# Packed loads on two issue queues, a tap-by-tap convolution and a step size chain by halves in a four-layer kernel

## What was changed

- Seven small inputs come as one array, `pack`, with one load. The identity and the two attention weights come as another, `eyeqk`. That one and the two halves of the convolution filter are issued by ScalarE; SyncE issues the rest, with batches 1 to 3 of the context and of x in one load each, and four of the five large weights behind the first store of B and C.
- `w_conv` works on two taps at a time, and `conv` runs tap by tap instead of channel half by channel half.
- For batch 0 the step size chain runs by halves of the channels (`pieces`). Its logarithm gets a buffer of its own, and the positive part becomes a call by itself (`relu_dt`).
- The first two `drive` products of batch 0 move from GpSimd to VectorE.
- The orders of all five engines are new.

```diff
 NG, NZ, NBC = 3, 2, 2
+NPACK = D + 3 * T + T * XR + T * NST + 2
...
-sm_qk 0, sm_qk 1, sm_energy 0, sm_energy 1, conv 0, sm_turn 0, sm_turn 1, xdbl 0, sm_qk 2, dt_rows 0,
-sm_energy 2, conv 1, skip 0, xdbl 1, sm_qk 3, sm_turn 2, sm_energy 3, ysum 0 0, ysum 0 1, weight_sums 0,
...
+conv 0, sm_qk 0, xdbl 0, sm_energy 0, dt_rows 0, sm_qk 1, conv 1, sm_energy 1, xdbl 1, skip 0, sm_turn 0,
+dt_rows 1, sm_qk 2, sm_energy 2, ysum 0 0, sm_turn 1, sm_turn 2, sm_qk 3, ysum 0 1, ysum 0 2, ysum 0 3,
+weight_sums 0, weight_sums 1, ysum 0 4, ysum 0 5, sm_energy 3, conv 2, weight_means 0, ysum 0 6, ysum 0 7,
+sm_turn 3, weight_means 2, weight_means 1, xdbl 2, turn_y 0, dt_rows 2, skip 1, ysum 1 0, ysum 1 1, turn_q1 0,
...
-sm_bias 0, sm_bias 1, sm_exp 0, sm_exp 1, silu_u 0, sm_copy 0, exp_a, copy_xd 0, sm_bias 2, exp_dt 0,
-sm_copy 1, sm_exp 2, ln_dt 0, silu_u 1, decay 0 0, decay 0 1, weight_abs 0, copy_xd 1, weight_abs 1, decay 0 2,
-decay 0 3, sm_bias 3, sm_copy 2, weight_abs 2, weight_abs 3, weight_abs 4, decay 0 4, decay 0 5, exp_dt 1,
...
+silu_u 0, sm_bias 0, copy_xd 0, exp_a, relu_dt 0, exp_dt 0, sm_exp 0, sm_bias 1, ln_dt 0, silu_u 1, decay 0 0,
+copy_xd 1, sm_copy 0, decay 0 1, sm_bias 2, exp_dt 1, decay 0 2, weight_abs 0, decay 0 3, sm_exp 1, sm_exp 2,
+weight_abs 1, relu_dt 1, sm_copy 1, decay 0 4, decay 0 5, weight_abs 2, sm_bias 3, weight_abs 3, sm_copy 2,
+weight_abs 4, decay 0 6, decay 0 7, ln_dt 1, weight_sign 3, sm_exp 3, decay 1 0, decay 1 1, weight_sign 4,
...
-w_conv, eye_bf16, diag_d, sm_max 0, sm_max 1, sm_norm 0, sm_norm 1, z_stats 0, sm_max 2, z_stats 1, a_neg,
-lost 0, softplus 0, sm_norm 2, dt_u 0, scan 0 0, scan 0 1, read_out 0 0, read_out 0 1, scan 0 2, scan 0 3,
-sm_max 3, z_stats 2, read_out 0 2, weight_scales 0, read_out 0 3, weight_scales 1, scan 0 4, read_out 0 4,
...
+w_conv, z_stats 0, z_stats 1, z_stats 2, a_neg, sm_max 0, z_stats 3, diag_d, eye_bf16, lost 0, sm_norm 0,
+sm_max 1, softplus 0, dt_u 0, drive 0 0, drive 0 1, scan 0 0, read_out 0 0, scan 0 1, read_out 0 1, sm_max 2,
+scan 0 2, read_out 0 2, scan 0 3, sm_norm 1, lost 1, sm_norm 2, read_out 0 3, scan 0 4, read_out 0 4, scan 0 5,
+read_out 0 5, weight_scales 0, weight_scales 1, scan 0 6, scan 0 7, sm_max 3, softplus 1, dt_u 1, read_out 0 6,
+read_out 0 7, weight_center 0, sm_norm 3, scan 1 0, read_out 1 0, scan 1 1, gate_y 0, read_out 1 1,
...
-root_z 0, one_plus 0, root_z 1, residue 0, mean_z 0, drive 0 0, drive 0 1, drive 0 2, drive 0 3, pair 0 0,
-pair 0 1, drive 0 4, drive 0 5, drive 0 6, pair 0 2, weight_round 0, pair 0 3, weight_round 3, weight_round 4,
...
+root_z 0, mean_z 0, one_plus 0, root_z 1, mean_z 1, root_z 2, residue 0, drive 0 2, drive 0 3, drive 0 4,
+one_plus 1, pair 0 0, pair 0 1, drive 0 5, pair 0 2, drive 0 6, residue 1, drive 0 7, pair 0 3, pair 0 4,
+pair 0 5, weight_round 0, weight_round 3, weight_round 4, mean_z 2, drive 1 0, pair 0 6, pair 0 7, drive 1 1,
...
-load_ctx 0, load_qk, load_ctx 2, load_ctx 1, load_eye, load_conv, load_small, load_weight 0, load_x 3,
-load_had, load_weight 2, load_ctx 3, load_weight 1, load_x 0, load_weight 3, load_x 1, store_bc 0, load_c 0 0,
-load_b 0 0, load_b 0 1, load_b 0 2, store_bc 1, load_b 0 3, load_x 2, load_c 0 1, load_weight 4, load_c 0 2,
...
+load_pack, load_ctx0, load_weight 0, load_x0, load_ctx, load_dtw, load_x, load_had, store_bc 0, load_c 0 1,
+load_b 0 0, load_b 0 1, load_c 0 0, load_b 0 2, load_weight 2, load_weight 1, store_bc 1, load_c 0 2,
+load_b 0 3, load_weight 4, load_weight 3, load_b 1 1, load_c 1 0, load_b 1 0, load_c 0 3, load_c 1 1,
+load_b 1 3, load_b 1 2, store_bc 2, load_c 1 3, load_c 1 2, load_c 2 0, load_b 2 0, load_b 2 1, load_c 2 1,
...
+        PACK = sb("PACK", [P, NPACK])
+        INW = PACK[:, 0:D]
+        VEC = PACK[:, D:D + 3 * T].rearrange("p (i t) -> p i t", i=3)
+        XPW = PACK[:, D + 6:D + 6 + T * XR].rearrange("p (t r) -> p t r", t=T)
+        ALOG = PACK[:, D + 86:D + 86 + T * NST].rearrange("p (t n) -> p t n", t=T)
+        BQK = PACK[:, NPACK - 2:NPACK]
+        EYEQK = sb("EYEQK", [P, 3, P])
+        EYE = EYEQK[:, 0, :]
+        WQK = EYEQK[:, 1:3, :]
         WCONV = sb("WCONV", [P, TAPS, D])
...
-        LNB = WB
+        LNB = sb("LNB", [P, T, L])
...
+        def pieces(b):
+
+            return [(0, 1), (1, 2)] if b == 0 else [(0, 2)]
...
+        def wait_drives(eng, n):
+
+            if n > GV:
+                eng.wait_ge(s_g, n - GV)
+            else:
+                eng.wait_ge(s_gv, n)
...
+            def load_pack():
+                sync.dma_start(PACK[:, :], pack).then_inc(d_pack, 16)
+
+            def load_ctx0():
+                sync.dma_start(CT[:, 0, TAPS - 1:], ctxT[:, 0, :]).then_inc(d_ctx0, 16)
...
-                for c in range(T):
-                    for k in range(TAPS):
-                        mm = pe.matmul(PB[:, c * L:(c + 1) * L], WCONV[:, k, c * P:(c + 1) * P],
-                                       CT[:, b, k:k + L], start=(k == 0), stop=(k == TAPS - 1))
+                    pe.wait_ge(s_ax, 2 * b)
+                for k in range(TAPS):
+                    pe.wait_ge(s_wconv, k // 2 + 1)
+                    for c in range(T):
+                        mm = pe.matmul(PB[:, c * L:(c + 1) * L], WCONV[:, k, c * P:(c + 1) * P], CT[:, b, k:k + L],
...
             def exp_dt(b):
+                act.wait_ge(d_pack, 16)
                 act.wait_ge(s_dtp, b + 1)
-                act.wait_ge(d_vec, 48)
                 if b > 0:
-                    act.wait_ge(s_lost, b)
-                    act.wait_ge(s_dt, b)
-                for c in range(T):
-                    act.activation(EB[:, c, :], PB[:, c * L:(c + 1) * L], ACT.Abs,
-                                   bias=VEC[:, 1, c:c + 1]).then_inc(s_ax, 1)
+                    act.wait_ge(s_lost, 2 * b)
+                for lo, hi in pieces(b):
+                    for c in range(lo, hi):
+                        act.activation(EB[:, c, :], PB[:, c * L:(c + 1) * L], ACT.Abs,
+                                       bias=VEC[:, 1, c:c + 1]).then_inc(s_ax, 1)
+                    act.wait_ge(s_ax, 2 * b + hi)
+                    act.activation(EB[:, lo:hi, :], EB[:, lo:hi, :], ACT.Exp, scale=-1.0).then_inc(s_e, hi - lo)
+
+            def relu_dt(b):
+                act.wait_ge(d_pack, 16)
+                act.wait_ge(s_dtp, b + 1)
+                if b > 0:
+                    act.wait_ge(s_dt, 2 * b)
                 for c in range(T):
                     act.activation(RELU[:, c, :], PB[:, c * L:(c + 1) * L], ACT.Relu,
                                    bias=VEC[:, 1, c:c + 1]).then_inc(s_relu, 1)
-                act.wait_ge(s_ax, 2 * (b + 1))
-                act.activation(EB[:, :, :], EB[:, :, :], ACT.Exp, scale=-1.0).then_inc(s_e, 1)
 
             def ln_dt(b):
-                act.wait_ge(s_lost, b + 1)
-                act.activation(LNB[:, :, :], WB[:, :, :], ACT.Ln).then_inc(s_ln, 1)
+                if b > 0:
+                    act.wait_ge(s_dt, 2 * b)
+                for lo, hi in pieces(b):
+                    act.wait_ge(s_w1e, 2 * b + hi)
+                    act.activation(LNB[:, lo:hi, :], WB[:, lo:hi, :], ACT.Ln).then_inc(s_ln, hi - lo)
...
+            for i in range(2):
+                act.dma_start(CW[:, 2 * i:2 * i + 2, :], convw[2 * i:2 * i + 2, :].partition_broadcast(P))\
+                    .then_inc(d_cw[i], 16)
+            act.dma_start(EYEQK[:, :, :], eyeqk).then_inc(d_eyeqk, 16)
...
             def w_conv():
-                dve.wait_ge(d_in, 16)
-                dve.wait_ge(d_cw, 16)
-                dve.tensor_tensor(WCONV[:, :, :], CW, INW[:, :].unsqueeze(1).to_broadcast([P, TAPS, D]),
-                                  ALU.mult).then_inc(s_wconv, 1)
+                dve.wait_ge(d_pack, 16)
+                for i in range(2):
+                    dve.wait_ge(d_cw[i], 16)
+                    dve.tensor_tensor(WCONV[:, 2 * i:2 * i + 2, :], CW[:, 2 * i:2 * i + 2, :],
+                                      INW.unsqueeze(1).to_broadcast([P, 2, D]), ALU.mult).then_inc(s_wconv, 1)
...
-                dve.wait_ge(s_ln, b + 1)
-                dve.wait_ge(s_res, b + 1)
                 if b > 1:
                     dve.wait_ge(s_da, STEPS * (b - 1))
-                    dve.wait_ge(s_dtu, b - 1)
-                dve.tensor_tensor(DT[:, b % 2, :, :], LNB[:, :, :], RELU[:, :, :], ALU.add).then_inc(s_dt, 1)
+                    dve.wait_ge(s_dtu, 2 * (b - 1))
+                for lo, hi in pieces(b):
+                    dve.wait_ge(s_ln, 2 * b + hi)
+                    dve.wait_ge(s_res, 2 * b + hi)
+                    dve.tensor_tensor(DT[:, b % 2, lo:hi, :], LNB[:, lo:hi, :], RELU[:, lo:hi, :], ALU.add)\
+                        .then_inc(s_dt, hi - lo)
 
             def dt_u(b):
-                dve.wait_ge(s_dt, b + 1)
                 dve.wait_ge(s_u, 2 * (b + 1))
                 if b > 1:
-                    dve.wait_ge(s_g, STEPS * (b - 1))
```

(107 more changed lines are left out.)

208 lines of the change are left out of this document (78 added, 130 removed).

## The program it belongs to

```python
# layer 1, inside: L = 256 positions, 256 channels, 16 states, 4 taps
x = einsum('bld,ed->bel', ctx, in_proj_w)
x = silu(conv(x, conv_w, 4 taps, per channel) + conv_b)
dt_low, Bm, Cm = split(einsum('bdl,ed->bel', x, x_proj_w), [8, 8 + 16])
dt = softplus(einsum('brl,dr->bdl', dt_low, dt_proj_w) + dt_proj_b)
A = -exp(A_log)
def step(state, (d, b, c, u)):                # over the positions
    dA = exp(d[..., None] * A)
    state = state * dA + (d * u)[..., None] * b[:, None, :]
    return state, einsum('bdn,bn->bd', state, c)
y = (scan(step) + D * x) * silu(layernorm(x_in))
# the four layers
x = x + layer1(ctx, layernorm(x))
x = x + gated_hadamard_ffn(layernorm(x))      # 256 -> 1024 -> 256, int8 rows, ternary weights
x = x + (layernorm(x) @ softmax(q(ctx) @ k(ctx)^T))
x = x + quantized_gelu_ffn(layernorm(x))      # 256 -> 1024 -> 256, ternary weights
```

## Where the time went without the edit

| what | value |
|---|---|
| time, median of 3 runs | 340.82 us (339.84 to 341.97) |
| profiled execution | 340.7 us, span 338.9 us |
| PE busy | 251.3 us (74%) |
| DVE busy | 261.3 us (77%) |
| ACT busy | 204.9 us (60%) |
| POOL busy | 194.8 us (57%) |
| chain that ended last | PE 34%, issue 17%, DVE 16%, POOL 16%, DMA 9%, ACT 7% |

### Profiler output for the unedited kernel

One profiled execution on the slowest core, in us unless ns is written; L12 is line 12 of the kernel. 1 busy time (PEld: TensorE's weight loads), 2 busy tenths in 40 slices (PEclk: granted clock), 3 DMA queues, 4 the chain that ended last, 5 costly groups with the idle time before them and its releaser, 6 DMA issues.

```text
span 338.9 us, 3866 instructions
## 1 busy us (share of the span) xinstructions
PE 251.3 (74%) x1052; PEld 168.0 (50%) x1052; DVE 261.3 (77%) x473; ACT 204.9 (60%) x377; POOL 194.8 (57%) x157
## 2 busy tenths in 40 slices
PE   4884075866677676868778786757896988799896
PEld 3662054543325553446456653513585743487565
DVE  0523997997457888998788989897798978887655
ACT  2788868995365857674528775573674722715270
POOL 0016999844569566983889657675993551210222
PEclk9999565996587979989999979795699999999999
DMA  5885282300041005042204034300042000000000
GB/s 152 297 345 187 89 311 70 124 0 1 3 120 69 0 0 187 17 148 85 77 0 131 0 119 146 126 0 1 0 102 103 0 2 0 0 31 3 15 3 31
DMA packets 9734, 26.21 MB, mean 77 GB/s; under 512 B 2024, under 2 KB 4208, under 8 KB 9072
## 3 DMA queue, kind: packets, MB, share of 16 engines
q1 hardware_dynamic: 9712, 25.96, 23.0%
HBM read 24.78 MB, written 1.18 MB: 77 GB/s over the span
## 4 chain that ended last, share of the span: by engine, by line
PE 34%; issue 17%; DVE 16%; POOL 16%; DMA 9%; ACT 7%; SPq 1%; DVEq 0%; POOLq 0%; ACTq 0%
POOL G L1288 7%; DMA BS<-bc 5%; POOL PR L1298 5%; PE R L701 4%; PE R L584 4%; PE R L608 3%; PE R L445 3%; PE Y L481 3%; DVE Z L1011 3%; DVE HP L1001 2%; DMA bc<-XD 2%; DMA CS<-bc 2%; ACT HP L773 2%; PE R L498 1%; ACT SG L819 1%
## 5 line engine op out<-in xcount | busy, mean ns | idle before, releaser
L1288 POOL TENSOR_TENSOR G<-BS,DTU 128x1024 f32<-128x1024 f32 x32 | 74.9, 2352 | 11.5 <-DVE DTU L934 4.7
L1001 DVE TENSOR_TENSOR_SCAN HP<-HP,G 128x1024 f32<-128x1024 f32 x32 | 73.0, 2289 | 4.6 <-POOL G L1288 3.4
L1298 POOL TENSOR_TENSOR PR<-Z 128x512 f32<-128x512 f32 x32 | 41.2, 1294 | 23.7 <-DVE Z L1011 14.7
L773 ACT ACTIVATE HP<-DT,ANEG 128x255 f32<-128x255 f32 x128 | 53.0, 460 | 0.1
L481 PE MATMUL Y<-PR,EYE 128*128 128x256 f32 x128 | 40.7, 457 | 8.1 <-POOL PR L1298 8.1
L1011 DVE TENSOR_TENSOR Z<-CS,HP 128x1024 f32<-128x1024 f32 x32 | 38.5, 1215 | 1.9 <-issue 1.5
L481 PEld LDWEIGHTS Y<-PR,EYE 128*128 128x128 f32 x128 | 28.2, 232 | 18.3 <-POOL PR L1298 12.1
L1267 POOL TENSOR_TENSOR RS<-VE,MHALF 128x2 f32<-128x2 f32 (+1 forms) x15 | 10.1, 675 | 37.7 <-DVE VE L1035 36.3
L675 PE MATMUL R<-WFC,X3T 128*128 128x512 f32 x52 | 25.5, 612 | 6.8 <-ACT HG L867 4.9
L608 PE MATMUL R<-HAD,XTS 128*128 128x256 f32 x112 | 27.9, 404 | 1.4 <-ACT XTS L826 1.4
L701 PE MATMUL R<-WPR,HT 128*128 128x256 f32 x112 | 25.8, 383 | 3.1 <-DVE XO L1229 3.1
(11 more groups left out here) (217 smaller groups left out, 566.6 us busy)
## 6 DMA issues: line engine op xcount, KB each, us to landing
CS<-bc SPq DMA_DIRECT2D x16, 512.0 KB, 4.1
BS<-bc SPq DMA_DIRECT2D x16, 512.0 KB, 4.6
XM<-in_wgate SPq DMA_DIRECT2D x1, 1024.0 KB, 5.1
X<-in_x SPq DMA_DIRECT2D x4, 256.0 KB, 8.3
HG<-in_wdown SPq DMA_DIRECT2D x1, 1024.0 KB, 8.6
HA<-in_wup SPq DMA_DIRECT2D x1, 1024.0 KB, 10.2
WFC<-in_wfc SPq DMA_DIRECT2D x1, 1024.0 KB, 12.3
WPR<-in_wproj SPq DMA_DIRECT2D x1, 1024.0 KB, 9.6
```

Of the source, the lines that this page charges most:

```text
L773: i = act.activation(HP[:, g % 2, n, 1:L], DT[:, b % 2, c, 1:L], ACT.Exp, scale=ANEG[:, c, NQ * q + n:NQ * q + n + 1])
L1001: dve.tensor_tensor_scan(hh, hh, G[:, g % NG, :, :].rearrange("p n l -> p (n l)"), 0.0, ALU.mult, ALU.add).then_inc(s_scan, 1)
L1288: pool.tensor_tensor(G[:, g % NG, :, :], BS[:, n % NBC, :, :], DTU[:, b % 2, c, :].unsqueeze(1).to_broadcast([P, NQ, L]), ALU.mult).then_i ...
L1298: pool.tensor_tensor(PR[:, g % 2, :, :], Z[:, g % NZ, 0:2, :], Z[:, g % NZ, 2:4, :], ALU.add).then_inc(s_pair, 1)
```

## Measured

New time over old: 0.9611, so faster.

The changed kernel takes 327.24 us (326.5 to 329.45, median of 4 runs) against 340.87 us (339.84 to 341.97; a fourth run stands beside the three of the table before), a ratio of 0.9611 (95% interval 0.9553 to 0.9668). That is 13.6 us less, where 10 were forecast. Two kernels of the experiments had runs over 1.5% slower than their fastest (four of ten, and one of four), and the times given for these two are medians of their other runs.

What follows compares the result with a forecast made beforehand. The prediction took VectorE as the fullest engine in the middle and the head as where the change clearly acts: 340.8 us less 8 for the earlier first scan and 2 for the new orders, about 331 us, 8 in 10 between 321 and 340.

Steps and rivals of the forecast that it cites:

- The first scan 8 us earlier: Head: earlier loads and convolution, with the step size chain ending near 25.5 us, start the first scan about 8 us earlier.
- The convolution's price: Head: the convolution starts from 5.5 us, is allowed 5.5 us, and ends near 11 instead of 16 us.
- The store of B and C with its broadcast: Head: with four weights issued later, these take 3 and 5 us instead of 5.64 and 6.01; B ready near 22 us.
- The step size chain and the decays: Head: the step size chain, with batch 1's silu still ahead of the first decay, ends near 25.5 us.
- the price of the first product on VectorE: Head: the first product should cost about 1.23 us on VectorE, like the equally large filter product, not 2.35 on GpSimd.
- A scan that starts earlier moves the rest with it: Middle: VectorE is the fullest engine (34.87 of 40 us in a sample window), so an earlier scan should move the rest.
- The new orders worth 2 us: The new orders of the engines were put at 2 us of gain.
- VectorE's added work given back by the statistics: Middle: VectorE takes 2 x 1.23 us more of products and gives back about as much in statistics moved into the head.
- The way to a slower kernel: Middle: products, weights and decays out of step, some 0.45 us at each of 32 scans, losing 14 us, ending at 345.

## Review

### Why the time fell, and where the prediction's sum was wrong

The main cause of the measured gain is the new orders. They put the step size and the first two scans of batch 1 ahead of the closing of batch 0 (the product with which its later layers begin), and so fill time in which VectorE, the fullest engine, waited for batch 0's second layer. The closing of batch 1 comes 14.0 us earlier (140.7 instead of 154.7 us); the kernel takes 13.6 us less. Over the whole span VectorE stands idle 24.4 us less (77.6 to 53.2 us), against 11.5 us more of busy time (261.3 to 272.8 us). 9.0 us of the idle time went in the head, ahead of the first scan, and 16.7 us between the first scan and the last closing; the tail took 1.3 us back.

For about half of the gain the orders need the new head (packed loads, the convolution ahead of the attention products, the step size chain by halves). The new orders behind the old head took 334.31 us against 340.05 us of the kernel before (ratio 0.9816, 0.9771 to 0.9862). The new head with the old orders behind its second scan took 341.88 us against 340.05 us (1.0042, 1.0009 to 1.0074), though joining the two orders adds waits there. The full change took 327.24 us against 340.87 us (0.9611). About 7 us thus come only when both are there. Which part of the head they need is not shown: the new loads and code under whole old orders took 339.76 us against 339.89 us (0.999, 0.9957 to 1.0023), but in that kernel TensorE began with the attention products, which could start at 10.63 instead of 4.90 us, as their weights now land behind the convolution's filter; so it does not price the loads by themselves.

The forecast was 331 us with a range from 321 to 340 us, so time and direction were met. Its terms were not, and that their sum came near is in part luck: 8 us were put on the head, which gave nothing with the old orders behind it, and 2 us on the orders, which gave 5.7 us alone.

**The first scan 8 us earlier.** The earlier loads and convolution were to bring it to about 25.8 us. It came 4.05 us earlier (33.80 to 29.75 us). The convolution's price was right: 5.64 us against the 5.5 us allowed, while its start was 1.2 us late, as the context landed at 6.67 us. (In the kernel before, the two loads of the filter product were the ninth and tenth issued, not the eighth and ninth as the prediction had it; the sum does not hang on it.) The store of B and C with its broadcast, allowed 3 and 5 us, was not the limit, as the first products waited for the step size. Two steps failed. The step size chain and the decays were done at 27.83 us instead of the 25.5 us forecast: 1.3 us of that is the late end of the convolution, 1.0 us came behind it. The other is the price of the first product on VectorE: taken as 1.23 us from a multiplication of the same size, it took 3.38 us while GpSimd ran a product of its own from 25.14 to 27.61 us. The second took 1.21 us. So the first scan waited 1.9 us more. With GpSimd's product held until both were done, the two took 2.35 us together, the first scan came at 28.23 us, and the kernel took 325.97 us. With both products left on GpSimd the first scan came at 28.11 us and the kernel took 324.82 us (324.0 to 326.79). Moving them was no gain; the medians make it a loss of 2.4 us, though the intervals of the ratios overlap.

The Trainium skill ("SBUF — State Buffer", section "Who interferes with whom") states that a VectorE instruction with two SBUF inputs contends with a GpSimd instruction that reads SBUF. The trace agrees: 3.38 us beside GpSimd's product, which the product on VectorE outlasts by 1.1 us (28.69 against 27.61 us), and about 1.2 us without it.

**A scan that starts earlier moves the rest with it.** This step failed under the old orders, and held only with the new ones: between the new orders behind the old head and the full change, the first scan comes 3.75 us earlier and the first closing 4.4 us. With the new loads under whole old orders the first scan came at 36.9 us, 3.1 us later than before, and the first closing at 78.0 us, as before (78.1 us). With the new head in front of old orders the first scan came at 29.6 us and the first closing at 80.3 us, though there the joining of the two orders adds idle time. The stretch that follows had VectorE waiting for the second layer of batch 0, in the kernel before for 3.44, 1.98 and 2.33 us ahead of three of its products, and it was 73.8 to 76.6 us long in all four kernels in which old orders filled it.

**The new orders worth 2 us.** This term was too small. Alone they gave 5.7 us. They put the step size and two scans of batch 1 ahead of batch 0's closing, so that its first scan starts at 75.22 instead of 98.32 us, and the distance between the first two closings fell from 76.6 to 59.8 us (62.7 us with the old head). VectorE's idle time in it fell from 17.2 to 9.5 us; the rest is VectorE's work, 9.1 us, most of which now stands ahead of the first closing. Neither of two kernels with the new orders only part of the way kept a gain: with old orders again from the end of batch 0's scans the kernel took 344.99 us, and with old orders from the closing of batch 1 it took 343.82 us, where the next stretch grew to 78.4 us. Both also wait where the orders are joined, so they do not show that no part of the new orders is worth anything by itself.

**VectorE's added work given back by the statistics.** The two products were to be balanced by statistics moved into the head. VectorE's busy time rose by 11.5 us instead of staying level. The two products are 4.6 us of it. Most of the rest is the same work running longer. The lines of two groups, busy us and mean ns, before:

```profile
L959 DVE TENSOR_SCALAR HT<-HT,RINV 128x256 f32<-128x256 f32 x8 | 4.8, 639 | 0.1
...
L1069 DVE TENSOR_SCALAR XN<-XN,QS 128x256 f32<-128x256 f32 x8 | 2.6, 359 | 0.0
```

and after:

```profile
L1004 DVE TENSOR_SCALAR HT<-HT,RINV 128x256 f32<-128x256 f32 x8 | 9.3, 1201 | 0.1
L1114 DVE TENSOR_SCALAR XN<-XN,QS 128x256 f32<-128x256 f32 x8 | 6.8, 880 | 0.0
```

Eight instructions of the same shape each, 4.5 and 4.2 us dearer. One place in the timeline after, VectorE and then GpSimd, shows it happen:

```profile
94.51 4.87 DVE L1114 TENSOR_SCALAR XN<-XN,QS 128x256 f32<-128x256 f32 x2
...
94.55 4.69 POOL L1338 TENSOR_TENSOR G<-BS,DTU 128x1024 f32<-128x1024 f32 x2
```

Two small instructions last as long as the two GpSimd products that started with them. Whether this happens hangs on which instructions meet, and it need not cost time: in the kernels with the products put back and with GpSimd held, the second group took 346 ns each, and the stretch in which it lies, from the first closing to the second, was no shorter (59.8 and 60.7 us, against 59.8 us).

**The way to a slower kernel**, new waits at the 32 scans in the middle, did not come: between the first scan and the last closing VectorE's idle time fell from 37.6 to 20.9 us.

What stays open: with the new orders, the new head starts the first scan 3.75 us earlier than the old head does (29.75 against 33.50 us), but the kernel ends about 7 us earlier. 2.9 us of the difference arise between the closings of batches 0 and 1 (59.8 against 62.7 us, at the same VectorE busy time within 0.1 us). The traces show where: VectorE waits 1.62 instead of 2.73 us ahead of the last gated product of batch 0's second layer, and 0.69 instead of 2.17 us for the first 16 matmuls of its Hadamard transform. With the old head and then with the new one these ran as:

```profile
119.41 5.41 PE L610 MATMUL R<-HAD,XTS 128*128 128x256 f32 x16 [0.50 <-ACT XTS L828]
...
114.02 3.72 PE L625 MATMUL R<-HAD,XTS 128*128 128x256 f32 x16 [0.39 <-ACT XTS L853]
```

TensorE's granted clock was 0.68 over the 5.41 us and 1.00 over the 3.72 us (0.50 is the lower of its two levels, 1.2 GHz, and 1.00 the higher, 2.4 GHz). In both kernels TensorE had stood still for about 6 us, waiting for VectorE, and then worked at 0.50; with the new head the clock rose between 109 and 112 us, ahead of these matmuls (0.90 over that stretch), and with the old head it was at 0.51 until 116.5 us and fell again during them. In the profiled executions of all four kernels with the new head and the new orders up to the closing of batch 1 the 16 matmuls took 3.72 us, in the five others 5.39 to 5.41 us. So part of the 7 us is TensorE's clock. Why it rises earlier with head and orders together, no run separates.

### What to carry to other kernels

Find the fullest engine, cut the span at the points where one batch hands over to the next, and read its idle time in each stretch: a gain in the head is only kept if no later stretch waits for something else. Orders that move work ahead into such waits should be followed to the end of the kernel: here two that went back to the old orders part of the way took 344.99 and 343.82 us, slower than the kernel before, as work that was moved is missing where it stood and new waits arise where the orders meet. Loads belong to the orders too: packed for a kernel that begins with the convolution, they delayed one that begins with the attention products. Before a product moves to VectorE, look at what GpSimd does in the same microseconds.

### What was not expected of the hardware

A multiplication with two inputs in SBUF took 3.38 us on VectorE beside a GpSimd product, and 1.21 us without one. Single instructions of 0.35 us (128x256, one tensor input) took up to 2.53 us in the same way. The scans, which have one of their inputs in PSUM, kept 2273 to 2298 ns in all 32 cases. None of these delays shows as a wait in the profile; they are part of the instruction's own time, and only its duration beside that of equal ones tells.
